# The last turn of two kernel-similarity layers: half Gram blocks and kernel matrices turned by TensorE, with a tile of its own for the last pair's rows

## The edit

In the last turn of the second layer alone, the names in the ring go from `SHORT` to `FINAL`. PE adds the transpose of each half Gram block into the same PSUM banks ("wide"), turns the row norms into a column form in the ring (r), turns the kernel matrix in the ring (h), from which ACT and DVE take its high and low parts, and makes the pair's own last product (y) in the same turn. DVE multiplies and ACT exponentiates straight from PSUM, with the squared norms as ACT's bias. The rows of the last pair are loaded into `x_tr` at the end of the turn before, and are summed, normalised and stored from there. The allocations of the new tile and semaphores are left out below.

```diff
...
 TURNOVER = BETWEEN + ("a0", "a1", "a2", "a3", "b0", "c0", "c1", "b1", "b2", "b3",
                               "l0", "l2", "d0", "d1", "l1", "l3", "o0", "o1", "o2", "o3", "g0", "g2", "g1", "g3")
-SHORT = BETWEEN
+FINAL = ("r0", "k0", "k1", "r1", "v0", "v1", "k2", "k3", "h0", "y0", "v2", "v3", "h1", "y1", "y2", "y3")
 def halves(names):
-    return sum({"k": 0, "c": 0, "d": 0, "a": 3, "b": 3}.get(n[0], 1) for n in names)
+    return sum({"k": 0, "c": 0, "d": 0, "r": 0, "y": 0, "a": 3, "b": 3}.get(n[0], 1) for n in names)
...
                          halves(OPENING) + halves(FULL) * u + layer * (halves(TURNOVER) - halves(FULL)))
-        def last_order():
-            shorter = len(FULL) - len(SHORT)
-            return Order(ATTEND, len(OPENING) + len(FULL) * LAYERS * PAIRS - len(ATTEND) - shorter
-                         + (LAYERS - 1) * (len(TURNOVER) - len(FULL)), 0)
         FIRST = Order(OPENING, 0, 0)
...
                     turn(2 * two + 1, 1, FULL, layer, True)
                 turn((layer + 1) * PAIRS - 2, 0, FULL, layer, True)
-                turn((layer + 1) * PAIRS - 1, 1, TURNOVER if more else SHORT, layer, more)
+                turn((layer + 1) * PAIRS - 1, 1, TURNOVER if more else FINAL, layer, more)
...
             if name[0] == "v":
                 return v2[:, HI, i], v2[:, LO, i]
+            if name[0] == "h":
+                return (kT2[:, h, i].rearrange("p m f -> p (m f)") for h in (HI, LO))
             return wvo2[:, HI, i], wvo2[:, LO, i]
...
                 sp.dma_start(kT[:, b].rearrange("p q x t -> p (q x t)"), k_dram[b]).then_inc(kT_loaded[b], 16)
-            def store(before, pair, b):
+            def store(before, pair, b, src=s):
                 sp.wait_ge(y_ready, BC * before + NC * (b + 1))
                 sp.dma_start(pair_rows(pair)[:, NC * b:NC * (b + 1)],
-                             s[:, NC * b:NC * (b + 1)]).then_inc(y_stored, 16)
+                             src[:, NC * b:NC * (b + 1)]).then_inc(y_stored, 16)
...
                     step(layer * PAIRS + pair, pair - 1, pair, pair + 2, FULL, layer)
                 step(layer * PAIRS + LAST - 1, LAST - 2, LAST - 1, 0 if more else None, FULL, layer)
-                step(layer * PAIRS + LAST, LAST - 1, LAST, 1 if more else None, TURNOVER if more else SHORT, layer)
+                if more:
+                    step(layer * PAIRS + LAST, LAST - 1, LAST, 1, TURNOVER, layer)
+            sp.wait_ge(xT_ready, ND * LAYERS * PAIRS)
+            sp.dma_start(x_tr[:], pair_rows(LAST)).then_inc(last_rows, 16)
             for b in range(B):
-                store(LAYERS * PAIRS - 1, LAST, b)
+                store(LAYERS * PAIRS - 2, LAST - 1, b)
+            for b in range(B):
+                store(LAYERS * PAIRS - 1, LAST, b, x_tr)
             sp.wait_ge(y_stored, START + 16 * B * LAYERS * PAIRS)
...
             def turn(u, par, names, layer, ahead):
                 before = names is not BEGIN
+                if names is FINAL:
+                    norms(u, 0)
+                    norms(u, 1)
+                    kernel_low(u - 1, 1)
+                    for b in range(B):
+                        row_scales(u - 1, b)
+                    for b in range(B):
+                        pool.wait_ge(y_ready, BC * (u - 1) + NC * (b + 1))
+                        row_scales(u, b)
+                    return
                 if ahead:
...
                 x_low(0, 0, t)
             pairs(pool, turn)
-            kernel_low(LAYERS * PAIRS - 1, 1)
-            for b in range(B):
-                row_scales(LAYERS * PAIRS - 1, b)
         @block.scalar
         def _(act):
             def high(order, name, par):
                 act.wait_ge(ring_full, order.filled(name))
-                nc.scalar.activation(target(name, par)[HI], ring[:, order.bank(name)], ACT.Copy).then_inc(hi_ready, 1)
+                hi, _ = target(name, par)
+                nc.scalar.activation(hi, ring[:, order.bank(name)], ACT.Copy).then_inc(hi_ready, 1)
...
                                      kT[:, b].rearrange("p q x t -> p x q t"), ACT.Copy).then_inc(kT_hi, 1)
-            def normalise(before, b):
+            def normalise(before, b, of=s):
                 act.wait_ge(ln_step, 2 * (B * before + b) + 2)
                 for i in range(NC * b, NC * (b + 1)):
-                    nc.scalar.activation(s[:, i], s[:, i], ACT.Identity, bias=nmr[:, i:i + 1],
+                    nc.scalar.activation(of[:, i], of[:, i], ACT.Identity, bias=nmr[:, i:i + 1],
                                          scale=rstd[:, i:i + 1]).then_inc(y_ready, 1)
...
                         nc.scalar.activation(t_g[:, i], half[:, i, 1], ACT.Exp, scale=inv_s2[:]).then_inc(eg_ready, 1)
+                def exps_of_banks(b):
+                    act.wait_ge(gram_summed, b + 1)
+                    act.wait_ge(gbias_ready, b + 1)
+                    for i in range(NC * b, NC * (b + 1)):
+                        nc.scalar.activation(t_g[:, i], gram[:, i, 1], ACT.Exp, bias=gbias[:, i:i + 1],
+                                             scale=inv_s2[:]).then_inc(eg_ready, 1)
                 def x_highs(*chunks):
                     if ahead:
                         for t in chunks:
                             x_high(u + 1, 1 - par, t)
+                if names is FINAL:
+                    halves_out(0, 0)
+                    halves_out(0, 1)
+                    halves_out(1, 0)
+                    exps_of_banks(0)
+                    halves_out(1, 1)
+                    kernel_high(u - 1, 1)
+                    exps_of_banks(1)
+                    highs("v0", "v1")
+                    normalise(u - 1, 0)
+                    highs("h0", "v2", "v3", "h1")
+                    normalise(u - 1, 1)
+                    for b in range(B):
+                        normalise(u, b, x_tr)
+                    return
                 x_highs(0, 1, 2, 3)
...
             pairs(act, turn)
-            kernel_high(LAYERS * PAIRS - 1, 1)
-            for b in range(B):
-                normalise(LAYERS * PAIRS - 1, b)
...
                                             ALU.max).then_inc(sqm_ready, 1)
+                def exp_shifts(b):
+                    of = slice(NC * b, NC * (b + 1))
+                    dve.wait_ge(nsq_ready, BC * u + NC * (b + 1))
+                    nc.vector.tensor_scalar(gbias[:, of], nsq[:, of], inv_s2[:], None, ALU.mult).then_inc(gbias_ready, 1)
+                def adjacency_of_bank(b):
+                    dve.wait_ge(ring_full, order.filled(f"r{b}"))
+                    bank = order.bank(f"r{b}")
+                    for c in range(NC):
+                        nc.vector.tensor_tensor(t_l[:, NC * b + c], ring[:, bank, 0:C], adj_off[:, c],
+                                                ALU.mult).then_inc(ring_free if c == NC - 1 else last_adjr, 1)
+                def cosines_of_banks(b):
+                    dve.wait_ge(gram_summed, b + 1)
+                    dve.wait_ge(last_adjr, b + 1)
+                    dve.wait_ge(ring_free, order.filled(f"r{b}"))
+                    for i in range(NC * b, NC * (b + 1)):
+                        dve.wait_ge(eg_ready, BC * u + i + 1)
+                        nc.vector.scalar_tensor_tensor(
+                            out=t_l[:, i], in0=gram[:, i, 0], scalar=0.0, in1=t_l[:, i],
+                            op0=ALU.max, op1=ALU.mult, accum_out=deg[:, b, 0, i - NC * b:i - NC * b + 1]).then_inc(tl_ready, 1)
+                def own_residual(i):
+                    name = f"y{i}"
+                    dve.wait_ge(ring_full, order.filled(name))
+                    if i == 0:
+                        dve.wait_ge(last_rows, 16)
+                    nc.vector.tensor_tensor(x_tr[:, i], ring[:, order.bank(name)], x_tr[:, i],
+                                            ALU.add).then_inc(ring_free, 1)
+                    dve.wait_ge(ring_free, order.filled(name))
+                    nc.vector.bn_stats(stats[:, i], x_tr[:, i]).then_inc(stats_ready, 1)
+                def own_moments(b):
+                    dve.wait_ge(ln_step, 2 * (B * (u - 1) + b) + 2)
+                    row_moments(u, b)
                 def half_transposed(b):
...
                         for t in chunks:
                             x_transposed(u + 1, t)
+                if names is FINAL:
+                    diagonals(0, 0)
+                    diagonals(0, 1)
+                    squares(0)
+                    exp_shifts(0)
+                    diagonals(1, 0)
+                    diagonals(1, 1)
+                    squares(1)
+                    exp_shifts(1)
+                    adjacency_of_bank(0)
+                    cosines_of_banks(0)
+                    gaussians(0)
+                    normalisers(0)
+                    combine(0)
+                    attended(u - 1, 0, order)
+                    adjacency_of_bank(1)
+                    lows("v0", "v1")
+                    cosines_of_banks(1)
```

(70 more changed lines are left out.)

## What the kernel has to compute

```python
# x: (32, 256, 512) float32.  Two layers before this (attention, neighbour hop), then twice:
def layer(h, adj, W_lang, W_grav, W_V, W_O, gate_logit, log_sigma):
    z_l, z_g, v = h @ W_lang.T, h @ W_grav.T, h @ W_V.T          # per batch 256 x 512
    zn  = z_l / max(norm(z_l), EPS)
    A_l = max(zn @ zn.T, 0) * not_eye
    sq  = sum(z_g * z_g, -1)
    d2  = max(sq + sq.T - 2 * z_g @ z_g.T, 0)
    A_g = exp(-d2 / (2 * sigma**2)) * not_eye
    K_l = row_stochastic(A_l * adj)                              # divided by the row sum
    K_g = row_stochastic(A_g * adj)
    K   = w_l * K_l + (1 - w_l) * K_g
    return (K @ v) @ W_O.T
x = layernorm(x + layer(x, adj, ...))                            # layer 2
x = layernorm(x + layer(x, adj, ...))                            # layer 3
```

## The kernel as it stood

| | |
|---|---|
| median of three runs | 1837.62 us (1836.16 to 1844.17) |
| profiled execution | 1840.5 us, span 1838.7 us |
| granted TensorE clock, whole span | 0.991 |
| PE / DVE / ACT / POOL busy | 97% / 81% / 51% / 40% |
| chain that ended last: PE, issue, DVE | 53%, 9%, 6% |
| last matmul of the last Gram halves ends | 1788.5 us into the span |

### Profiler output for the unedited kernel

How to read it: one execution, slowest core, us unless ns; L and a number is a source line. 1 busy time by engine, 2 the same in 40 slices (tenths; PEclk the granted TensorE clock), 3 DMA queues, 4 the chain that set the end, 5 groups by cost and what they waited for, 6 DMA issues and landing times.

```text
span 1838.7 us, 32150 instructions
## 1 busy us (share of the span) xinstructions
PE 1786.4 (97%) x8984; PEld 1497.1 (81%) x8984; DVE 1486.3 (81%) x4338; ACT 934.7 (51%) x2075; POOL 741.0 (40%) x815
## 2 busy tenths in 40 slices
PE   6999999999999999999999999999999999999994
PEld 6998989987678888887888877678888888888883
DVE  5878888787478888888888877588888888888886
ACT  5777878776344444444444444344444444444442
POOL 5989899897122322223322222122222332222221
PEclk9999999999999999999999999999999999999997
DMA  2333323336346766766666676266676666676644
GB/s 98 104 114 118 121 103 125 114 118 197 93 115 160 168 167 159 167 169 158 156 167 165 164 164 162 79 165 172 157 165 178 154 156 169 164 168 160 176 136 136
DMA packets 440865, 270.21 MB, mean 147 GB/s; under 512 B 288368, under 2 KB 362864, under 8 KB 440816
## 3 DMA queue, kind: packets, MB, share of 16 engines
q1 hardware_dynamic: 440816, 269.63, 55.8%
HBM read 168.83 MB, written 100.73 MB: 147 GB/s over the span
## 4 chain that ended last, share of the span: by engine, by line
PE 53%; issue 9%; DVE 6%; DMA 2%; POOL 2%; ACT 1%; SPq 1%; POOLq 0%; ACTq 0%; DVEq 0%
PE l_ring L1518 21%; PE l_ring L1560 12%; PE wide L1597 10%; PE l_ring L1564 10%; DMA half_blocks<-l_turned 1%; POOL l_xT L1086 1%; DVE l_turned L1371 1%; DMA l_halfT<-half_blocks 1%; PE l_ring L1543 1%; POOL l_rstd L1074 1%; DVE l_uT L1237 1%; DVE l_half L1391 0%; DVE l_stats L1312 0%; DVE l_t_l L1445 0%; SPq L987 0%
## 5 line engine op out<-in xcount | busy, mean ns | idle before, releaser
L1081 POOL TENSOR_TENSOR l_kT<-l_kT 128x512 fp32r<-128x512 f32 x64 | 82.9, 1295 | 697.9 <-ACT l_kT L1154 697.9
L1518 PE MATMUL l_ring<-l_wvo,l_xT 128*128 128x512 f32 x1536 | 358.7, 389 | 0.1
L1518 PEld LDWEIGHTS l_ring<-l_wvo,l_xT 128*128 128x128 f32 x1536 | 288.2, 188 | 60.4 <-DVE l_v L1237 0.6
L1118 ACT ACTIVATE l_uT<-l_ring 128x512 fp32r<-128x512 f32 x256 | 151.7, 596 | 275.8 <-PE l_ring L1564 275.8
L1597 PE MATMUL wide<-l_uT,l_xT 128*128 128x512 f32 x1024 | 237.3, 389 | 0.0
L1597 PEld LDWEIGHTS wide<-l_uT,l_xT 128*128 128x128 f32 x1024 | 192.2, 188 | 40.0
L1237 DVE TENSOR_TENSOR l_uT<-l_ring,l_uT 128x512 fp32r<-128x512 f32 x256 | 168.4, 677 | 69.1 <-ACT l_uT L1118 64.6
L1518 PE MATMUL l_ring<-l_v,l_kT 128*128 128x512 f32 x768 | 187.2, 393 | 15.4 <-issue 14.4
L690 PE MATMUL wide<-a_y,a_e 128*128 128x258 f32 x1536 | 193.7, 285 | 0.4 <-POOL a_e L329 0.4
L690 PEld LDWEIGHTS wide<-a_y,a_e 128*128 128x128 f32 x1536 | 189.2, 191 | 0.7 <-POOL a_e L329 0.6
L1518 PEld LDWEIGHTS l_ring<-l_v,l_kT 128*128 128x128 f32 x768 | 145.6, 190 | 46.9 <-issue 14.8
(11 more groups left out here) (144 smaller groups left out, 3278.7 us busy)
## 6 DMA issues: line engine op xcount, KB each, us to landing
l_x_tr<-out_x SPq DMA_DIRECT2D x128, 256.0 KB, 4.6
half_blocks<-l_turned SPq DMA_DIRECT2D x256, 128.0 KB, 3.0
l_halfT<-half_blocks SPq DMA_DIRECT2D x64, 512.0 KB, 4.7
l_s<-out_x SPq DMA_DIRECT2D x32, 1024.0 KB, 5.8
out_x<-l_s SPq DMA_DIRECT2D x64, 512.0 KB, 5.5
a_x_in<-in_x SPq DMA_DIRECT2D x32, 512.0 KB, 3.3
a_x_res<-in_x SPq DMA_DIRECT2D x32, 512.0 KB, 4.1
out_x<-a_yout SPq DMA_DIRECT2D x32, 512.0 KB, 2.8
```

Of the source, the lines that this page charges most:

```text
L1081: nc.gpsimd.tensor_tensor(lo, kT[:, b].rearrange("p q x t -> p x q t"), hi.bitcast(F32), ALU.subtract).then_inc(kT_ready, 1)
L1118: nc.scalar.activation(target(name, par)[HI], ring[:, order.bank(name)], ACT.Copy).then_inc(hi_ready, 1)
L1518: ins = nc.tensor.matmul(ring[:, bank], lhs(l, k), rhs(r, k), start=(n == 0), stop=(n == 3 * len(ks) - 1))
```

## On the chip

The edit hardly moved the run time (-0.36%).

The changed kernel takes 1833.50 us (median of eight runs, 1830.92 to 1834.43), the kernel before, timed again beside it, 1840.37 us (eight runs, 1836.16 to 1844.17): a ratio of 0.9964, 95% interval 0.9955 to 0.9974, so 6.6 us less by the ratio, 5 to 8 us by its interval. The profiled execution took 1832.24 us, its span is 1830.4 us.

What follows compares the result with a forecast made beforehand. PE bounds the kernel up to 1788.5 us, then a chain alternating between DVE and PE: 23 us of DVE, then 5.5, 5.5, 2, 1.4 and 6.4 us, giving 1833. Span taken near 1832.7, time 1831.5 us, range 1824 to 1838.

Steps and rivals of the forecast that it cites:

- The size of the change: Whole kernel: a span near 1832.7 us, 6 us less than before, so a time of 1831.5 us.
- The prediction's end of the last Gram matmul: Last turn, PE: the last Gram half was put as ending 1788.5 us into the span.
- PE has to wait in front of y0: Last turn, PE: idles some 6 us before y0, which stands ahead of v2 and v3 in order.
- The change removes both trips through DRAM: After the last Gram half: both trips and DVE's block turns and sums go; about 28 small PE transposes fit into idle time.
- DVE's chain up to h0: DVE after the last Gram half: kernel matrices, rows of the pair before and low parts, 23 us, to about 1812.
- the work on the kernel matrices: DVE: diagonals, both batches' cosines, Gaussians, normalisers and combinations, some 14 us.
- The rows of the pair before: DVE ahead of h0's end: four residual rows, each 0.68 + 0.69 us, with moments, 6.5 us.
- the low parts: DVE: low parts of v0, v1 and h0, 2 us.
- PE behind y0: PE from about 1812: v2 and v3, 24 matmuls, 5.5 us at 0.227 us each; y0 and y1 to y3 another 5.5.
- up to 3 us: PE's clock probably falls in the idle time before y0; this cost, unless DVE waits counted in full overlap.
- What follows the last statistics: End of the kernel: 6.4 us from the last statistics to the end of the span.
- The way to a slower kernel: Last turn: DVE's waits each add a microsecond, PE at half clock adds 11 us; ends about 1847 us; slower: chance 0.04.

## Review

### Why the prediction was nearly right in time and only partly in its reasons

**The main cause.** The kernel went from 1840.37 to 1833.50 us because PE sums each half Gram block with its transpose in PSUM, 1.1 us after the last half for batch 0 and 4.9 us for batch 1, so that DVE can begin the kernel matrices almost at once: they are done 6.8 and 15.6 us after the last Gram matmul instead of 22.5 and 28.9. With the Gram halves and the row norms sent through DRAM again, the kernel matrices left to PE and the orders of DVE and ScalarE fitted to that, the kernel took 1839.08 us beside 1839.32 us of the kernel before (ratio 1.0005), so the gain was gone. With them left to PE and the kernel matrices sent through DRAM, it took 1826.41 us (0.9932), so they are enough for the whole gain.

**Where the rest went.** Of 13 to 16 us only 6.8 reach the end. PE waits 5.86 us in front of y0, the first part of the pair's own product, until DVE has finished the rows of the pair before and made the low part of h0, the turned kernel matrix of the first batch; v2 and v3, the values of the second batch, which need nothing of that, stand behind y0. With these two made ahead of y0, and the other engines' orders fitted to it, the kernel took 1823.60 us, ratio 0.9916.

**The size of the change.** It was put at 6 us less (1831.5 us from 1837.62) and measured at 6.6 us less by the ratio. That the time itself came out 2 us higher is the kernel before, which gave 1840.37 us over eight runs beside it; the time lies inside the stated range of 1824 to 1838 us, and within 0.5%, as was held likeliest. That the size fits so well is partly luck. The prediction's end of the last Gram matmul, 1788.5 us, was that of the 24th of 32, and the true one is 1790.27 us. From its mark to its span of 1832.7 us are 44.2 us; the kernel before has 48.4 us from the true end, so the sum amounts to 4.2 us less, not 6. The changed kernel has 41.6 us. The stretch up to y0 was put 3.6 us too long and the matmuls behind y0 2.1 us too short, and these two partly cancel.

**PE has to wait in front of y0.** Foreseen, with some 6 us of idle time; measured 5.86 us. It was read rightly from the order of names, but not priced: this wait, filled with v2 and v3, was worth as much as the whole change (7.3 us by the traces, 8.8 by the ratios).

**The change removes both trips through DRAM.** This is the step that failed. The prediction booked both as removed costs, and only the trip of the Gram halves was one. With the trip of the kernel matrices put back alone the kernel took 1826.41 us, 5.9 us less than the full change by the ratios (0.9932 against 0.9964) and 4.8 us by the traces. Turning those matrices on PE takes 0.60 us for four blocks, but the split into high and low parts then falls in part to DVE, behind the second batch's matrix and the rows of the pair before, and y0 starts 19.4 us after the Gram instead of 15.3. The turn on PE is no loss in itself: with v2 and v3 ahead of y0 it stayed there, and the kernel took 1823.60 us. Whether the trip would still be better with v2 and v3 ahead of y0 was not run. The Trainium skill ("VectorE: DVE Perf Modes", Rules for kernel authors) advises TensorE for a 128 x 128 transpose where PSUM will do as its place. The Gram halves agree with it: summed 1.1 us after the last half for batch 0. For the kernel matrices the trace has the short transposes too, and in the order of this change the run through DRAM was still faster, for what has to follow the transpose.

**DVE's chain up to h0, put at 23 us.** Measured 19.4 us. The term that was mis-sized is the work on the kernel matrices, put at 14 us: by the chain of the kernel after it took 6.75 us for batch 0 with its diagonals, 0.65 us for the second batch's adjacency product and 3.85 us for the rest, 11.25 us. The trace of the kernel before already had 4.5 us for one batch, from its adjacency product to its combination (1814.66 to 1819.20). The rows of the pair before (6.4 us) and the low parts (1.8 us) came about as put.

**PE behind y0.** y0, v2 and v3 were put at 6.8 us (30 matmuls at 0.227 us) and took 8.9 us, from 1808.26 to 1817.17, because the clock had fallen in the wait, to 0.50 from 1806 to 1812 us: y0's six matmuls took 2.72 us, 0.45 us each. These 2.1 us lie inside the "up to 3 us" that the prediction named and then left out of its sum. On the other side, y1 belongs to batch 0 and fills most of the time in which h1, the matrix of the second batch, is split, so that h1, y1, y2 and y3 took 5.2 us and not 6.1. What follows the last statistics took 6.5 us against 6.4 put down.

**The way to a slower kernel.** The prediction's way to 1847 us, with waits of DVE in each step and all of v2, v3 and y at half clock, did not come: up to h0, DVE's only wait behind the last Gram matmul that the list of waits shows is 0.3 us for ScalarE, and only y0 and a part of v2 and v3 ran slowly.

**The rows' own tile.** The prediction gave it no term, and at most some 2 us were missed by that: with the rows in the old tile, loaded behind the stores, the kernel took 1833.82 us (ratio 0.9971, 0.9960 to 0.9983), not clear of the changed kernel, and its trace ends 43.9 us after the last Gram matmul instead of 41.6. An expectation written for that run, that it would cost 10 us, was wrong: DVE waited 10.1 us for the rows, in a stretch in which it would have waited for v2 and v3 most of the time anyway.

### What to carry to other kernels

Price each part of a change by the wait that it ends: of two round trips of the same kind, the one that stood between the last matmul and the first dependent work was the gain (a ratio of 1.0005 to the kernel before with it put back); the other had other work to hide behind, and putting it back cost nothing (0.9932). When a chain gets shorter, look at what stands behind its new wait in the order of the engine's work: two values behind the wait instead of ahead of it cost 7 to 9 us here, 2.1 us of it as a lower clock. An engine's wait costs only what would have been done in it: 10.1 us of waiting for a load moved the end by 2.3 us in the trace, and by too little to be told from nothing in the times.

### What the runs showed of the hardware

A small DVE operation waited for GpSimd. From the timeline of the kernel after, all engines, where GpSimd makes a low part and DVE multiplies two tiles of 128 x 2 from SBUF:

```profile
1792.22 1.29 POOL L1089 TENSOR_TENSOR l_kT<-l_kT 128x512 fp32r<-128x512 f32 x1 [1.87 <-ACT l_kT L1170]
1792.32 1.20 DVE L1506 TENSOR_TENSOR l_deg<-l_deg,l_rn 128x2 f32<-128x2 f32 x1
...
1802.19 0.16 DVE L1506 TENSOR_TENSOR l_deg<-l_deg,l_rn 128x2 f32<-128x2 f32 x1
```

The same operation takes 0.16 us alone, and 1.20 us when it begins 0.1 us behind GpSimd's, ending with it (1793.51 and 1793.52 us). With the kernel matrices through DRAM it happened for both batches (1.20 and 1.10 us). The Trainium skill ("GPSIMD Engine Reference", Specifications) says that GpSimd's SBUF interfaces are shared with VectorE, with contention for instructions that have two SBUF inputs; the trace agrees, with 1.0 us at each such meeting on DVE's chain.

The transposes of PE overlap: one lasts 0.272 us by its record, and eight of 128 x 128 took 1.04 us from the first start to the last end, about 0.11 us apart, at a granted clock of 1.00.
